# The first attention's results turned by VectorE instead of TensorE, and one entry's added by GpSimd

## What was changed

In layer 0's attention VectorE turns the results of the first two entries (24 chunks) with its block transpose (blocks of 32x32) from `out_t` into `out_rows`, one tile after the multiply. Every chunk's result is stored in four transfers with pieces of 128 bytes into `attended_rows`, which has rows of x; those of the later entries lie there with each 32x32 block still turned over, and VectorE puts them right in the projection of layer 1 before it adds. The loads for entry 0 come earlier and in three portions, and GpSimd adds its results to its rows at the end of layer 0's attention. TensorE's turns of the results are gone from the projection. The diff, with one line around each part:

```diff
...
         self.inverses = nc.dram_tensor("inverse_sums", [GROUPS * CHUNKS, HG * QT, P], F32).ap()
+        self.rows = nc.dram_tensor("attended_rows", [B, N, D], F32).ap()
         self.x1 = nc.dram_tensor("x_between", [B, N, D], F32).ap()
...
         self.decided = m.sem("decided")
+        self.first_added = m.sem("first_added")
         self.cleared = m.sem("cleared")
...
 
-        return (self.mask[:].rearrange("p i n -> p (i n)").rearrange("p (s n) -> p s n", n=CHUNK),
-                self.spare(0, NT * D + 3 * KD * D, CHUNKS * CHUNK).rearrange("p (s n) -> p s n", n=CHUNK))
+        return (self.mask[:].rearrange("p i n -> p (i n)")[:, 0:NT // 2 * D].rearrange("p (t d) -> p t d", d=D),
+                self.spare(0, NT * D + 3 * KD * D, NT // 2 * D).rearrange("p (t d) -> p t d", d=D))
+
+    def turned_rows(self):
+        return self.mask[:].rearrange("p i n -> p (i n)")[:, NT // 2 * D:(NT // 2 + 1) * D]
 
...
             first_x = shared.first_rows()
-            att_pair, att_last = shared.attended()
-            att_ps = m.ps("att_ps", [P, 2, HALF])
+            attended = shared.attended()
+            att_turned = shared.turned_rows()
         xs = [first_x, shared.other_rows(layer)]
...
             att_loaded = [m.sem(f"att_loaded{c}") for c in range(CHUNKS)]
-            att_turned = m.sem("att_turned")
+            turned = m.sem("turned")
             x_added = m.sem("x_added")
...
 
-                slots = scratch.o[e * (KD * CHUNKS) + LATE:(e + 1) * (KD * CHUNKS) + LATE].rearrange("s p n -> p s n")
-                pool.wait_ge(att_turned, NT * (e - 1) + (c + 1) * QT)
-                pool.dma_start(att_pair[:, c:2 * CHUNKS:CHUNKS], slots[:, c:2 * CHUNKS:CHUNKS]).then_inc(att_loaded[c], 16)
-                pool.dma_start(att_last[:, c], slots[:, 2 * CHUNKS + c]).then_inc(att_loaded[c], 16)
+                if e >= 2:
+                    pool.wait_ge(x_added, NT * (e - 2) + (c + 1) * QT)
+                pool.dma_start(attended[c // 2][:, c % 2 * QT:(c % 2 + 1) * QT], scratch.rows[e, c * CHUNK:(c + 1) * CHUNK].rearrange("(t p) d -> p t d", p=P)).then_inc(att_loaded[c], 16)
 
...
                 tiles = slice(i * NT // PIECES, (i + 1) * NT // PIECES)
-                pool.wait_ge(x_added, NT * e + (i + 1) * NT // PIECES)
+                if e == 0:
+                    pool.wait_ge(shared.first_added, NT)
+                else:
+                    pool.wait_ge(x_added, NT * (e - 1) + (i + 1) * NT // PIECES)
                 pool.dma_start(scratch.x1[e, i * N // PIECES:(i + 1) * N // PIECES].rearrange("(t p) d -> p t d", p=P), xs[e % 2][:, tiles]).then_inc(x1_stored, 16)
...
                 for i in range(2):
-                    pool.wait_ge(out_stored[i], 16 * (GROUPS * CHUNKS // 2))
+                    pool.wait_ge(out_stored[i], 16 * HG * (GROUPS * CHUNKS // 2))
                 for e in range(B):
...
                 x = xs[e % 2]
-                if e == 0 and t % (NT // 2) == 0:
-                    dve.wait_ge(shared.x_loaded[t // (NT // 2)], 16 * (layer + 1))
+                if layer == 1 and e == 0:
+                    dve.wait_ge(shared.first_added, t + 1)
+                elif e == 0 and t % (NT // 2) == 0:
+                    dve.wait_ge(shared.x_loaded[t // (NT // 2)], 16)
                 elif t == 0:
                     dve.wait_ge(x_loaded[e % 2], 16 * PIECES * ((e + 1) // 2 + layer * (B // 2 - 1 + e % 2)))
-                if layer == 1:
-                    dve.wait_ge(att_turned, e * NT + t + 1)
-                    nc.vector.tensor_tensor(x[:, t], x[:, t], att_ps[:, t % 2, 0:D], ALU.add).then_inc(x_added, 1)
-                    dve.wait_ge(x_added, e * NT + t + 1)
+                if layer == 1 and e:
+                    if t % QT == 0:
+                        dve.wait_ge(att_loaded[t // QT], 16 * e)
+                    att = attended[t * 2 // NT][:, t % (NT // 2)]
+                    if e >= 2:
+                        nc.vector.transpose(att_turned, att).then_inc(turned, 1)
+                        dve.wait_ge(turned, (e - 2) * NT + t + 1)
+                        att = att_turned
+                    nc.vector.tensor_tensor(x[:, t], x[:, t], att, ALU.add).then_inc(x_added, 1)
+                    dve.wait_ge(x_added, (e - 1) * NT + t + 1)
                 nc.vector.bn_stats(stats[:, t], x[:, t]).then_inc(stats_done, 1)
...
         def _(pe):
-            def turn_att(e, t):
-                if t == 0 and e == 0:
-                    pe.wait_ge(shared.att_loaded, 32)
-                elif e and t % QT == 0:
-                    pe.wait_ge(att_loaded[t // QT], 32 * e)
-                if e * NT + t >= 2:
-
-                    pe.wait_ge(x_added, e * NT + t - 1)
-                for g in range(KD):
-                    att = att_pair[:, g * CHUNKS + t // QT] if g < 2 else att_last[:, t // QT]
-                    last = nc.tensor.transpose(att_ps[:, t % 2, g * P:(g + 1) * P], att[:, (t % QT) * P:(t % QT + 1) * P], ident[:])
-                last.then_inc(att_turned, 1)
-
             def turn_h(e, t):
...
                 pe.wait_ge(shared.ident_loaded, 16)
-            else:
-                for t in range(6):
-                    turn_att(0, t)
             for t in range(3):
...
                 multiply_v(0, t)
-                if layer == 1 and t + 6 < NT:
-                    turn_att(0, t + 6)
 
...
                     if e + 1 < B:
-                        if layer == 1:
-                            for t in looks(e, slot):
-                                turn_att(e + 1, t)
                         for t in turns(e, slot):
...
         out_t = m.sb("out_t", [P, 2, CHUNK])
+        if layer == 0:
+            out_rows = m.sb("out_rows", [P, 2, CHUNK])
         s_ps = m.ps("s_ps", [P, 2, N])
...
         out_stored = [m.sem(f"out_stored{i}") for i in range(2)]
+        divided = m.sem("divided") if layer == 0 else out_ready
         if layer == 1:
...
         GROUPS_PAST, ENTRIES_PAST = layer * GROUPS, layer * B
+        OUT = 16 * HG if layer == 0 else 16
+
+        TURNED = 2 * KD * CHUNKS if layer == 0 else 0
         LAST = GROUPS * TILES
...
             def store(d):
-                sp.wait_ge(out_ready, d + 1)
-                sp.dma_start(scratch.o[d + LATE], out_t[:, d % 2]).then_inc(out_stored[d % 2], 16)
+                if d < TURNED:
+                    sp.wait_ge(out_ready, d + 1)
+                else:
+                    sp.wait_ge(divided, d + 1)
+                if layer == 1:
+                    sp.dma_start(scratch.o[d + LATE], out_t[:, d % 2]).then_inc(out_stored[d % 2], 16)
+                    return
+
+
+                r, c = d // CHUNKS, d % CHUNKS
+                b, g = r // KD, r % KD
+                source = out_rows if d < TURNED else out_t
+                for j in range(HG):
+                    sp.dma_start(scratch.rows[b, c * CHUNK:(c + 1) * CHUNK, g * P + j * HD:g * P + (j + 1) * HD].rearrange("(a l) f -> l a f", l=HD),
+                                 source[j * HD:(j + 1) * HD, d % 2].rearrange("p (a f) -> p a f", f=HD)).then_inc(out_stored[d % 2], 16)
 
...
 
-            def load_for_projections():
+            def load_for_projections(c):
+
                 weights_in, x_in = following
+                if c == 3:
+                    for k in V_FIRST:
+                        load_weights(sp, shared, 1, weights_in, k)
+                    return
+                if c == 2:
+                    for half in range(2):
+                        load_first_rows(sp, shared, shared.first_rows(), x_in, half)
+                    return
                 sp.wait_ge(shared.bias_ready, B * NT)
-                first = scratch.o[LATE:LATE + KD * CHUNKS].rearrange("s p n -> p s n")
-                pair, last = shared.attended()
-                sp.dma_start(pair, first[:, 0:2 * CHUNKS]).then_inc(shared.att_loaded, 16)
-                sp.dma_start(last, first[:, 2 * CHUNKS:]).then_inc(shared.att_loaded, 16)
-                for half in range(2):
-                    load_first_rows(sp, shared, shared.first_rows(), x_in, half)
-                for k in V_FIRST:
-                    load_weights(sp, shared, 1, weights_in, k)
+                for half, into in enumerate(shared.attended()):
+                    sp.dma_start(into, scratch.rows[0, half * HALF:(half + 1) * HALF].rearrange("(t p) d -> p t d", p=P)).then_inc(shared.att_loaded, 16)
 
...
                     load_v(r + 1)
+                if c >= 2 and r == GROUPS - 2 and layer == 0:
+                    load_for_projections(c)
                 if c == 1 and r == GROUPS - 2:
...
                     for i in range(2):
-                        sp.wait_ge(out_stored[i], 16 * (KD * CHUNKS // 2))
+                        sp.wait_ge(out_stored[i], OUT * (KD * CHUNKS // 2))
                     sp.wait_ge(negated, (GROUPS - KD) * TILES)
                     if layer == 0:
-                        load_for_projections()
+                        load_for_projections(c)
```

(25 more changed lines are left out.)

## The computation

```python
h = jnp.maximum(_layernorm(x, axis=-1), 0.0)
x = x + _L0_gnn_ref(h, adj, ...)   # scores + beta * adj, masked where adj <= 0, softmax, times v
h = jnp.maximum(_layernorm(x, axis=-1), 0.0)
x = x + _L1_gnn_ref(h, adj, ...)   # scores + adj, softmax, times v, then @ Wo.T + bo
```

## Where the time went without the edit

| what | value |
|---|---|
| median of 3 runs | 3650.11 us (3649.51 to 3653.19) |
| the profiled execution's own time | 3650.65 us |
| its span in the trace | 3648.9 us |
| TensorE busy | 3611.1 us, 99% |
| VectorE busy | 3151.8 us, 86% |
| ScalarE busy | 2926.4 us, 80% |
| GpSimd busy | 802.1 us, 22% |
| DMA, mean | 156 GB/s, 568.98 MB |
| DMA packets | 338629, of which under 512 bytes 60448 |

### Profiler output for the unedited kernel

The page is one execution under the profiler, slowest core; times in us unless marked ns, Lnnn a source line. Parts: engine busy times, 40 slices in busy tenths (PEclk is TensorE's granted clock), DMA queues, the critical chain, the costliest instruction groups (busy, mean ns, idle before and its releaser), DMA issues. The chain is left out here.

```text
span 3648.9 us, 86814 instructions
## 1 busy us (share of the span) xinstructions
PE 3611.1 (99%) x31685; PEld 2865.9 (79%) x31685; DVE 3151.8 (86%) x5865; ACT 2926.4 (80%) x5373; POOL 802.1 (22%) x406
## 2 busy tenths in 40 slices
PE   8999999999999999999899999999999999999999
PEld 7887777777777777777788877777777777777779
DVE  7665999999999999999766679999999999999986
ACT  3224999999999999999422279999999999999982
POOL 2223445353526262710222100000000000000007
PEclk9999999999999999999999999999999999999999
DMA  7765535353535343434588644444343434343429
GB/s 259 272 241 192 152 94 153 89 152 92 154 96 146 105 143 105 139 107 126 191 322 321 256 151 134 130 121 137 112 138 109 139 111 135 106 138 108 136 86 338
DMA packets 338629, 568.98 MB, mean 156 GB/s; under 512 B 60448, under 2 KB 244512, under 8 KB 338208
## 3 DMA queue, kind: packets, MB, share of 16 engines
q1 hardware_dynamic: 324768, 517.74, 45.1%
q0 software_dynamic: 13440, 45.62, 3.8%
HBM read 386.21 MB, written 176.94 MB: 154 GB/s over the span
## 5 line engine op out<-in xcount | busy, mean ns | idle before, releaser
L928 DVE CUSTOM_DVE_ANT_0 rows_attend<-s_ps_attend,bias_shared 128x1024 f32<-128x1024 f32 x1536 | 1841.9, 1218 | 54.6 <-PE s_ps_attend L1012 5.7
L887 ACT ACTIVATE rows_attend<-rows_attend,neg_max_attend 128x1024 f32<-128x1024 f32 x1536 | 1786.2, 1163 | 2.1 <-DVE neg_max_attend L928 2.1
L1025 PEld LDWEIGHTS t_ps_attend<-ident_shared,rows_attend 128*128 128x128 f32 x12288 | 1403.4, 141 | 324.1 <-ACT rows_attend L887 162.6
L1025 PE MATMUL t_ps_attend<-ident_shared,rows_attend 128*128 128x128 f32 x12288 | 1616.3, 274 | 4.0 <-ACT rows_attend L887 2.0
L771 ACT COPY probs_attend<-t_ps_attend 128x512 f32<-128x512 f32 x1920 | 1119.5, 583 | 125.1 <-PE t_ps_attend L1025 124.2
L1012 PE MATMUL s_ps_attend<-k_st_shared,q_st_shared 128*128 128x512 f32 x3072 | 1089.0, 435 | 5.9 <-PEq L205 3.2
L771 DVE COPY probs_attend<-t_ps_attend 128x512 f32<-128x512 f32 x1152 | 792.0, 688 | 134.2 <-PE t_ps_attend L1025 133.7
L1039 PE MATMUL o_ps_attend<-probs_attend,v_attend 128*32 128x256 f32 x12288 | 742.2, 382 | 1.8 <-DVE probs_attend L771 1.8
L1039 PEld LDWEIGHTS o_ps_attend<-probs_attend,v_attend 128*32 128x32 f32 x12288 | 360.9, 109 | 336.3 <-issue 138.8
L1012 PEld LDWEIGHTS s_ps_attend<-k_st_shared,q_st_shared 128*128 128x128 f32 x3072 | 464.3, 191 | 8.6 <-issue 6.8
L639 PE MATMUL unit_ps_project<-h_t_project,w_parts_project 128*128 128x512 f32 x1728 | 429.3, 398 | 0.0
(11 more groups left out here) (64 smaller groups left out, 1394.4 us busy)
## 6 DMA issues: line engine op xcount, KB each, us to landing
q_st_shared<-q_parts SPq DMA_DIRECT2D x768, 128.0 KB, 3.1
k_st_shared<-k_parts SPq DMA_DIRECT2D x768, 128.0 KB, 2.7
bias_shared<-in_adj SPq DMA_DIRECT2D x128, 512.0 KB, 6.5
q_parts<-bias_shared SPq DMA_DIRECT2D x24, 1024.0 KB, 4.1
k_parts<-bias_shared SPq DMA_DIRECT2D x24, 1024.0 KB, 4.7
v_attend<-v_rows SPq DMA_DIRECT2D x48, 512.0 KB, 3.7
attended_t<-out_t_attend SPq DMA_DIRECT2D x192, 128.0 KB, 1.7
q_parts<-k_st_shared SPq DMA_DIRECT2D x24, 1024.0 KB, 4.3
```

What stands on the lines that cost most here:

```text
L887: nc.scalar.activation(rows[:, n % 4], rows[:, n % 4], ACT.Exp, bias=neg_max[:, n // TILES % 2, t:t + 1], scale=-1.0, accum_out=row_sums[: ...
L928: nc.vector.tensor_tensor_reduce(out=rows[:, n % 4], in0=s_ps[:, n % 2], in1=shared.bias_of(layer, b)[:, q], scale=-1.0, scalar=BIG, op0=A ...
L1025: last = nc.tensor.transpose(t_ps[:, (2 * n + half) % T_BANKS, k * P:(k + 1) * P], rows[:, n % 4, half * HALF + k * P:half * HALF + (k + 1 ...
```

## Timing with the edit

Change in run time: -0.29%.

| kernel | median | lowest to highest |
|---|---|---|
| before | 3649.74 us, 12 runs | 3648.84 to 3653.19 |
| changed | 3640.62 us, 12 runs | 3636.86 to 3643.42 |

The changed kernel takes 0.9971 of the time before (95% interval 0.9963 to 0.9979), 9.1 us less. Its profiled execution took 3641.57 us, with a span of 3639.7 us. TensorE's busy time fell from 3611.1 to 3595.6 us and VectorE's rose from 3151.8 to 3178.1 us; packets under 512 bytes went from 60448 to 162912.

What follows compares the result with a forecast made beforehand. TensorE was taken to bound the second projection, busy in all 50.00 us of the stretch. From 3650 us, 25 us removed and 10 us given back made 3635 us, range 3624 to 3648.

Steps and rivals of the forecast that it cites:

- 25 us saved: Layer 1's projection: 21.8 us from TensorE's turns for entries after the first, plus 3 us at the start.
- 10 us given back: Losses: 4 us for VectorE's attention turns, 5 us for the projection's DMA, 1 us for small store pieces.
- TensorE's turns, forecast 21.8 us: Second projection: removing three turns per row tile, 0.39 us, over 56 tiles after the first entry saves 21.8 us.
- The projection's start, forecast 3 us: First entry: four adds and turns less save 3 us, though ScalarE's weights and table load limit the start.
- DMA engines, 5 us lost: Projection: DMA engines already 0.90 busy, some 8% more pace; stores of queries and keys hold two buffers, losing 5 us.
- VectorE's turns in the attention, 4 us lost: First attention: 24 turns at 0.45 us, 11 us in all, partly absorbed by VectorE's copy waits; 4 us lost.
- Small pieces, 1 us lost: Results' stores in 128-byte pieces, four transfers a chunk, with two chunks before the buffer is needed, lose 1 us.
- VectorE's 48 turns in the projection and GpSimd's adds, nothing lost: Turns at 0.6 us, 29 us, fit VectorE's idle third; GpSimd's eight adds run beside the last two groups; no cost.

## Afterwards

### Why the prediction was right or wrong

The forecast was 3635 us, from 25 us saved and 10 us given back. Measured were 3640.62 us, a gain of 9.1 instead of 15 us, in the same direction. The main cause of the gain is what was named: TensorE sets the pace of layer 1's projection, and 168 of its turns left it. With TensorE's turns alone put back into the changed kernel, an entry of the projection went from 40.30 to 42.88 us (42.84 before), and the kernel to 3655.03 us. That is 3.5 us above the kernel before (interval -0.4 to +6.9), and VectorE's turns in the attention cost 3.5 us.

- **TensorE's turns, forecast 21.8 us: mis-sized, and the step that missed most.** I took the 1.03 us of busy time of eight turns and divided by eight, 0.39 us for a row tile's three. But 1.03 us holds the last turn's whole 0.275 us, most of which the next instruction overlaps. In the same trace the next matmul starts 0.80 us after the first of the eight, so a turn occupies 0.10 us and a row tile 0.30 us: 16.8 us for 56 row tiles. Measured were 16.2 us of the stretch, and 15.4 us when the turns were put back. The near match is not row tile by row tile. In the full entries a row tile was worth 0.32 us, but in the second entry TensorE gave part of it back: it waited 3.8 us for VectorE's rows there, against 2.4 us before.
- **The projection's start, forecast 3 us: 0.3 us lost.** The forecast took ScalarE's weights and table load as the limit of the square root. That was right, and it saved 0.9 us. Two things ate it. The last chunk now has four transfers for SyncE to issue, and with one of them left in that place the stage began 1.5 us sooner. And the turns of the results had kept TensorE at work there: without them it sat idle 8.8 us. The granted clock was then at half (the 1.2 GHz level) in 1775 to 1780 us and 0.59 in the next 5 us, where before it was 0.76 and then 1.00 in those. With 44 idle turns put in there, the eighth unit of values came 2.4 us earlier. Of that 0.8 us was left at the end of the stage, as the clock fell to half once more behind TensorE's wait for the second entry's rows and cost 1.6 us.
- **DMA engines, 5 us lost: mis-sized, 1.2 to 2.5 us.** They did go from 0.90 to 0.95 busy, and ScalarE waited longer for the stores of queries and keys (47.7 against 16.7 us). Little of that reached TensorE: waits of 0.4 us in the changed kernel and of 0.9 to 1.0 us in three variants with the same transfers. With an eighth of the projection's transfers left out, the stage was 1.2 us shorter, and that execution lost 1.3 us to a low clock besides. ScalarE is busy 14 of 50 us, so most of its waiting is slack.
- **VectorE's turns in the attention, 4 us lost: right.** 0.44 us a turn, 3.5 us in all; without them the 24 chunks took 353.96 us against 354.03 before.
- **Small pieces, 1 us lost: none that shows.** 64 chunks with 128-byte stores took 943.24 against 943.58 us, and up to 944.33 in the variants. The Trainium skill, page "DMA: Bandwidth & Descriptors", section "Why small descriptors are slow (HBM only)", says that small descriptors pay a fixed overhead each. No run here shows that overhead by itself; the DMA engines' share in 700 to 900 us went from 0.41 to 0.44 at 119 and 120 GB/s, and the pace stayed.
- **VectorE's 48 turns in the projection and GpSimd's adds, nothing lost: right.** The turns take 0.57 us each, and with TensorE's turns back the entry is that of before to 0.04 us. GpSimd's adds ended over 70 us before they were needed.

By the terms in the traces the change is worth some 13 us: 16.2 us gained in the projection and 0.9 at the end of layer 0's attention, less 3.5 for VectorE's turns and 0.3 at the start. That this is near the forecast 15 is in part luck: the saving was put some 8 us too high and the loss some 6 us too high (what the DMA engines took back is already off the 16.2 us). The profiled pair shows 9.4 up to layer 1's attention, because two borders came out longer in it: 2.3 us at the start of layer 0's attention, ahead of every instruction that the change touches, and 1.8 us at the start of layer 1's.

The first border has two parts. Here is GpSimd before, and in the changed kernel, with its last work of layer 0's projection and its first of the attention:

```profile
332.28 2.42 POOL L190 TENSOR_TENSOR bias_shared<-bias_shared,mask_shared 128x1024 f32<-128x1024 f32 x1
337.61 0.15 POOL L867 MEMSET inverse_attend<- 128x64 f32 x1 [2.92 <-POOLq L205]
```

```profile
334.10 2.41 POOL L195 TENSOR_TENSOR bias_shared<-bias_shared,mask_shared 128x1024 f32<-128x1024 f32 x1
339.15 0.15 POOL L885 MEMSET inverse_attend<- 128x64 f32 x1 [2.63 <-POOLq L210]
```

In five of the six executions of changed kernels GpSimd's work on the masks ended at 336.4 to 337.2 us, and the attention began exactly 2.63 us behind it, so GpSimd set the border. In the kernel before (334.7 us) and in the sixth (335.5 us) the attention began 0.41 us behind SyncE's last issue instead, as at the other borders. In the five that was 1.0 to 1.5 us late. Most of the rest is the clock: 0.66 and then 1.00 before, 0.52 and then 0.80 in the changed kernel (340 to 345 and 345 to 350 us). GpSimd's last three tiles run back to back from the landing of one load, at 304.7 us before and at 305.5 to 307.2 us in the six. Why that load landed later stays open, as the code up to there is the same.

At the second border it is the clock alone. Here is the kernel before at the border to layer 1's attention, and the changed one, in windows of TensorE (busy us, granted clock, DMA), counted from the same unit of values:

```profile
2120.10:2124.10 4.00, 1.29 (x6) 1.00 1.03 264
2124.10:2128.10 4.00, 3.65 (x24) 1.00 1.06 397
```

```profile
2108.90:2112.90 4.00, 1.29 (x5) 0.85 1.03 261
2112.90:2116.90 4.00, 4.00 (x13) 0.50 1.06 399
2116.90:2120.90 4.00, 4.00 (x23) 0.79 0.38 150
```

In 4 us TensorE gets through 24 matmuls at full clock and 13 at half. TensorE's idle time at this border was 1.65 us before and 1.70 to 1.71 us in four of the six. Yet the border took 18.05 us before and 18.10 us in the kernel without VectorE's turns in the attention, both at a clock of 1.00; 18.8 and 18.9 us in two where the clock was at half for some 3 us; and 19.89 us in the changed kernel, where it was at half for some 7 us. The two others idled longer, 2.3 and 3.8 us, and took 19.4 and 21.7 us; in the longest one SyncE still had six transfers to issue behind TensorE's last product, against two in the changed kernel.

The twelve timed runs of the changed kernel spread to match: four lie at 3636.9 to 3637.8 us with a mean clock of 0.998, the eight others at 3639.5 to 3643.4 with 0.995 to 0.997. The kernel before spreads as well: of 20 runs, eight with a mean clock of 0.998 or 0.999 lie at 3648.5 to 3651.4, and four with 0.996 at 3653.4 to 3654.2. So runs with the higher clocks differ by some 12 us (medians 3637.5 and 3649.7, not measured side by side), which is nearer to the 13 us of the terms than the 9.1 us of the medians. Whether the change makes the long borders more frequent, or whether a run draws them by chance, stays open: no run here settles it.

### What to carry to other kernels

Price an instruction that leaves a full TensorE by the distance from its start to the next one's, not by its duration or a burst's: the end of a burst is overlapped by the next instruction and is not saved. A wait of an engine with slack, such as ScalarE's for stores here, is no sign that the stage is bound by what it waits for; ask how much of it the full engine waits. Here that was 0.4 us of 47.7. At a border between stages, look which engine ends last, count what SyncE has left to issue, and see how long TensorE idles and at what clock it goes on: each cost a microsecond or two here. And where a gain of 9 us is measured on executions that differ by 6 us, compare stretch by stretch, over more than one execution.

### What the runs showed of the hardware

- The granted clock rose to full while TensorE did nothing but transposes. In the changed kernel with 44 idle transposes at the projection's start, TensorE had been idle for 3.3 us; they ran from 1768.17 to 1774.83 us, and the clock was 0.50 from 1769 to 1772, 0.92 in the next microsecond and 1.00 from 1773 on. The Trainium skill, page "TensorE: Matmul & The Clock Gate", section "Part 4: PE-mode transpose", says that the full clock does not engage for transposes, as they don't count as busy in the same way. This trace differs. For a transpose of 128x128 (in bf16) the page gives about 275 ns in a kernel's context. The trace agrees (274 ns on average, in f32), but what one costs in a row at full clock is 100 ns.
- The same idle time of TensorE did not always bring the same clock. At the border to layer 1's attention it was idle 1.7 us in four executions; the clock stayed at 1.00 in one and was at half for some 3 us in two and for some 7 us in one. In the second entry of the projection it waited 3.4 us in three executions, and the clock fell in one of them.
- Four transfers of one chunk's result took SyncE 1.78 us to issue, and one took 0.30 to 0.36 us. A new stage began 0.41 to 0.43 us after SyncE's last issue in 16 of the 21 borders traced, and in the five others 2.63 us after GpSimd's last instruction.
- A block transpose of 128x256 on VectorE takes 0.44 us and one of 128x384 0.57 us, against 0.21 us for 128x32. GpSimd adds 128x384 in about 1.0 us.
